# The up projection as seven products of quarters, and the second sequence's statistics, scales and normalising earlier

## The edit

From the third sequence on, two chunks of the up projection (even and odd) are one pair: a product of 2x2 quarters (hidden chunk by row half, over the two feature halves) written as seven products instead of eight. Each of the seven has 2 feature blocks x (high, low) = 4 matmuls of 256 columns. Five sums of row halves come from `sz_hi`/`sz_lo`, which the seven products of keys and values already have; four sums of sign quarters are made once, on GpSimd in the second sequence, and kept in DRAM. Products 1, 6, 7, 4 add up in one region X, whose state is copied out scaled (`snapshot`, ScalarE) after products 1, 6 and 7; VectorE joins such a copy with regions Y or Z (`join_*`). Relu then reads `full` from SBUF once. The first pair's products stand between the products of keys and values; query 0 stands ahead of the last two down chunks. Per pair the ring holds four groups (three of 256 KB, one of 128 KB), reloaded when their last product is done. In the second sequence the statistics move from chunk 6 to chunk 4, the scales' store and spread from 10/11 to 8/9, the normalising from chunks 12-15 to 10-13.

```diff
+PRODUCT_GROUP = {1: (0, 0), 2: (0, 2), 5: (1, 0), 6: (1, 2), 4: (2, 0), 3: (2, 2), 7: (3, 0)}
+LAST_OF_GROUP = (2, 6, 3, 7)
+PAIRS = 8
...
+            def next_group(b, j, g):
+                sp.wait_ge(up_mm, up_done(b, LAST_OF_GROUP[g], j))
+                up_group((j + 1) % PAIRS, g)
...
+                    if j == 4 and not last:
+                        sp.wait_ge(roots_due, b + 3)
+                        load_cols(b)
+                        store_scales(b)
...
+            def up_sums(j):
...
+                nc.gpsimd.tensor_tensor(t1, b12, b11, ALU.subtract).then_inc(up_sum_set, 1)
+                nc.gpsimd.tensor_tensor(t3, b22, b12, ALU.subtract).then_inc(up_sum_set, 1)
...
+            def snapshot(b, j, i):
...
+                nc.scalar.activation(snap[:, i - 1, :], X, ACT.Copy,
+                                     scale=uscale_c[:, c:c + 1]).then_inc(snapped, 1)
...
+                nc.scalar.activation(hid_hi[:, c % HID_SLOTS, :], full[:, c % 2, :], ACT.Relu).then_inc(relu_set, 1)
...
+            def join(b, j, c, rows, region, i):
+                nc.vector.scalar_tensor_tensor(out=rows(full[:, c % 2, :]), in0=region,
+                                               scalar=uscale_c[:, c:c + 1], in1=snap[:, i - 1, :], op0=ALU.mult,
+                                               op1=ALU.add).then_inc(joined, 1)
...
+                for j in range(PAIRS):
+                    if j:
+                        join_22(b, j)
+                        behind_join(base, b, j, last)
+                    join_12(b, j)
+                    summed_lo(b, 2 * j)
+                    summed_lo(b, 2 * j + 1)
+                    if j + 1 < PAIRS:
+                        join_11(b, j + 1)
+                    behind_split(base, b, j, last)
...
+            def up_product(b, p, j):
+
+                group, at = PRODUCT_GROUP[p]
+                if p in (1, 5, 7, 4):
+                    pe.wait_ge(up_in[group], b * 128 + (16 * j - 192))
+                if p == 1 and j:
+                    pe.wait_ge(copied, b * PAIRS + (j - 2 * PAIRS))
+                if p == 5 and j:
+                    pe.wait_ge(joined, joined_12(b, j - 1))
+                if p == 6:
+                    pe.wait_ge(snapped, snap_done(b, j, 1))
+                if p == 7:
+                    pe.wait_ge(snapped, snap_done(b, j, 2))
+                if p == 4:
+                    pe.wait_ge(snapped, snap_done(b, j, 3))
+                if p == 3:
+                    pe.wait_ge(joined, joined_22(b, j))
+                region = X if p in (1, 6, 7, 4) else Y if p in (5, 3) else Z
+                for k in range(2):
+                    sign = up_ring[:, group, at + k, :]
...
+                    mm(region, sign, hi, start=(p in (1, 5, 2) and k == 0), stop=False, skip_group_check=True)
+                    last = mm(region, sign, lo, start=False, stop=(k == 1), skip_group_check=True)
+                last.then_inc(up_mm, 1)
...
+            def sequence(b):
+                keys_values_7(b)
+                for j in range(1, PAIRS):
+                    even, odd = 2 * j - 2, 2 * j - 1
+                    up_product(b, 6, j)
...
+                    down_half(b, even, (0, 1))
+                    up_product(b, 7, j)
+                    down_half(b, even, (2, 3))
+                    if j < PAIRS - 1:
+                        down_half(b, odd, (0, 1))
+                    up_product(b, 4, j)
+                    up_product(b, 3, j)
+                    if j == PAIRS - 1:
+                        down_half(b, odd, (0, 1))
+                    down_half(b, odd, (2, 3))
...
+                    if j + 1 < PAIRS:
+                        up_product(b, 1, j + 1)
+                        up_product(b, 2, j + 1)
+                        up_product(b, 5, j + 1)
+                pe.wait_ge(a_set, b + 1)
+                query(0)
+                for c in (H - 2, H - 1):
+                    down_half(b, c, (0, 1))
+                    down_half(b, c, (2, 3))
```

More of the change, by code:

```diff
@@ L409, in _, with load_cols, store_scales, spread_scales @@
             down_raw(H - 1)
[L411 to L423, removed]
+            def load_cols(b):
+                sp.dma_start(xz[:], x_cols[b + 1].rearrange("k p s -> p k s")).then_inc(x_in, 16)
+            def store_scales(b):
+                sp.wait_ge(stats_set, b + 1)
+                sp.dma_start(row_scales[b + 1], nxt[:, 0:2, :]).then_inc(scales_out, 16)
+            def spread_scales(b):
+                sp.wait_ge(scales_out, b * 16 + 16)
+                sp.dma_start(kvb[:, 0].rearrange("p a d -> p (a d)"),
+                             row_scales[b + 1].rearrange("p a r -> (p a r)").partition_broadcast(P)
+                             ).then_inc(row_scales_in, 16)
+            def load_residual(b):
+                sp.dma_start(res[:], x[b].rearrange("(r p) d -> p r d", p=P)).then_inc(res_in, 16)
+            def store_out(b):
+                for r in range(R):
+                    sp.wait_ge(out_set, b * R + (r + 1))
+                    sp.dma_start(out[b].rearrange("(r p) d -> r p d", p=P)[r], res[:, r, :]).then_inc(out_dma, 16)
+            def plain_sequence(b, first):
                 if first:
@@ L473, in sequence @@
                             raw_quarter(1, 2 * (c - 7) + 1)
[L474 to L499, removed]
+                        if c == 8:
+                            store_scales(b)
+                        if c == 9:
+                            spread_scales(b)
+                store_out(b)
+            def sequence(b, last):
+                sp.wait_ge(out_dma, b * (16 * R))
+                load_residual(b)
+                for g in (0, 1, 3, 2):
+                    next_group(b, 0, g)
+                next_group(b, 1, 0)
+                for j in range(1, PAIRS):
+                    more = not last or j < PAIRS - 1
+                    for g in (1, 3):
+                        if more:
+                            next_group(b, j, g)
+                    if not last or 2 * j - 2 < KEEP:
+                        next_down(b, 2 * j - 2)
+                    if more:
+                        next_group(b, j, 2)
+                    if j == 5 and not last:
+                        spread_scales(b)
+                    if not last or 2 * j - 1 < KEEP:
+                        next_down(b, 2 * j - 1)
+                    if j + 1 < PAIRS and (not last or j + 1 < PAIRS - 1):
+                        next_group(b, j + 1, 0)
+                    if j in (1, 2) and not last:
+                        for r in (2 * j - 2, 2 * j - 1):
+                            sp.dma_start(xz[:, r, :], x[b + 1].rearrange("(r p) d -> r p d", p=P)[r]
+                                         ).then_inc(x_rows_in, 16)
+                    if j == 4 and not last:
+                        sp.wait_ge(roots_due, b + 3)
+                        load_cols(b)
+                        store_scales(b)
+                if not last:
+                    next_down(b, H - 2)
+                    next_down(b, H - 1)
+                store_out(b)
@@ L500, in _ @@
+            plain_sequence(0, True)
+            plain_sequence(1, False)
             with sp.Fori(2, LAST) as b:
-                sequence(b, False, False)
-            sequence(LAST, False, True)
+                sequence(b, False)
+            sequence(LAST, True)
             sp.wait_ge(out_dma, NB * R * 16)
@@ L603, in _ @@
                 late_split(n)
+            up_sums(0)
             for n in range(R):
                 turn(1, n, True)
-            pool.wait_ge(t_lo_set, 8)
-            row_quarters(1)
+            pool.wait_ge(acc_set, 2)
+            for j in range(1, PAIRS):
+                up_sums(j)
+            pool.wait_ge(t_lo_set, 7)
+            row_quarters(1, True)
             with pool.Fori(2, LAST) as b:
@@ L725, in scaled_q @@
                 for dst in (full[:, q % FULL_SLOTS, :], hid_hi[:, q, :]):
-                    last = nc.scalar.activation(dst, banks[4 + q][:], ACT.Identity, scale=acol[:, 0, q:q + 1],
+                    last = nc.scalar.activation(dst, banks[BANK_OF[q]][:], ACT.Identity, scale=acol[:, 0, q:q + 1],
                                                 bias=acol[:, 1, q:q + 1])
                 last.then_inc(q_set, 1)
[L730 to L748, removed]
-                else:
-                    norms(b, 0, False)
-                    norms(b, 1, False)
-                    norms(b, 2, False)
@@ new lines, in plain_sequence @@
+            def plain_sequence(b, first):
+                for n in range(R):
+                    if first and n == 0:
+                        transposed_hi(2, banks[4])
+                        transposed_hi(3, banks[5])
+                    norms(b, n, True)
+                    if first and n < 2:
+                        sign_up(2 * n)
+                        sign_up(2 * n + 1)
+                    if first and n == 2:
+                        sign_down(0)
+                        sign_down(1)
```

(188 more changed lines are left out.)

356 lines of the change are left out of this document (236 added, 120 removed).

## The program it belongs to

```python
def layernorm(x):  m = x.mean(-1); return (x - m) / sqrt(x.var(-1) + 1e-5)

xn = layernorm(x)                                     # x: 8 sequences x 512 rows x 512 features
# attention branch (its own layernorm with gamma, beta on top)
q, k, v = split(layernorm(xn) * gamma + beta) @ W_in + b_in
k, v = rotary(k, 256), rotary(v, 256)
a = 0.5 * sum_over_rows(k / |k| * v / |v|) + 0.5      # one factor per feature
attn = (a * q) @ W_out + b_out + xn
# feed-forward branch
hidden = relu(einsum('bsd,hd->bsh', xn, sign(up_weight)) * up_scale)          # 2048 hidden features
ffn = einsum('bsh,dh->bsd', hidden, sign(down_weight)) * down_scale * output_scale
out = x + attn + ffn
```

## Where the time went without the edit

| | |
|---|---|
| time, median of 3 runs | 825.64 us (825.29 to 827.24) |
| the profiled execution: its time, and its span | 827.16 us, 825.4 us |
| granted TensorE clock, mean | 1.00 of full speed |
| PE (matmul) busy | 818.3 us, 99% |
| PEld (weight load) busy | 674.4 us, 82% |
| DVE (VectorE) busy | 572.8 us, 69% |
| ACT (ScalarE) busy | 320.5 us, 39% |
| POOL (GpSimd) busy | 145.3 us, 18% |
| DMA engines busy | 43.8%, 139 GB/s |

### One profiled run, no edit

How to read it: one execution, slowest core, us unless ns; L and a number is a source line. 1 busy time by engine, 2 the same in 40 slices (tenths; PEclk the granted TensorE clock), 3 DMA queues, 4 the chain that set the end, 5 groups by cost and what they waited for, 6 DMA issues and landing times.

```text
span 825.4 us, 11505 instructions
## 1 busy us (share of the span) xinstructions
PE 818.3 (99%) x3630; PEld 674.4 (82%) x3630; DVE 572.8 (69%) x1067; ACT 320.5 (39%) x601; POOL 145.3 (18%) x162
## 2 busy tenths in 40 slices
PE   8999999999999999999999999999999999999998
PEld 6788888888888888888888888888888888888886
DVE  7965776689685685957859578695686856776423
ACT  5575333543443333433424335143341432424332
POOL 2468003002030020400203002130021201121000
PEclk9999999999999999999999999999999999999999
DMA  8377517463136632265223662346512555114511
GB/s 283 103 268 264 208 56 289 122 220 105 52 116 193 176 104 96 98 190 174 78 102 116 189 168 61 102 140 191 168 48 89 185 170 165 51 64 130 145 32 52
DMA packets 62716, 114.78 MB, mean 139 GB/s; under 512 B 7904, under 2 KB 8032, under 8 KB 62688
## 3 DMA queue, kind: packets, MB, share of 16 engines
q1 hardware_dynamic: 62688, 114.43, 43.8%
HBM read 97.60 MB, written 16.81 MB: 139 GB/s over the span
## 4 chain that ended last, share of the span: by engine, by line
PE 97%; DVE 2%; DMA 0%; SPq 0%; ACT 0%; issue 0%
PE bank L1350 14%; PE bank L1351 14%; PE bank L1364 14%; PE bank L1365 14%; PE bank L1233 8%; PE bank L1232 8%; PE bank L1231 8%; PE bank L1288 5%; PE bank L1290 5%; PE bank L1289 5%; PE bank L1372 1%; DVE win_lo L899 1%; PE bank L1245 0%; DMA res<-in_w_in 0%; PE bank L1238 0%; DVE zt_lo L892 0%
## 5 line engine op out<-in xcount | busy, mean ns | idle before, releaser
L1350 PE MATMUL bank<-zt_hi,up_ring 128*128 128x512 f32 x480 | 187.7, 391 | 0.0
L1351 PE MATMUL bank<-zt_lo,up_ring 128*128 128x512 f32 x480 | 186.9, 389 | 0.0
L1042 DVE TENSOR_TENSOR hid_lo<-full,hid_hi 128x512 fp32r<-128x512 f32 x128 | 94.4, 742 | 124.8 <-ACT hid_hi L713 124.5
L712 ACT ACTIVATE full<-bank,uscale_c 128x512 f32<-128x512 f32 x128 | 88.1, 688 | 230.5 <-PE bank L1351 230.1
L1364 PE MATMUL bank<-down_ring,hid_hi 128*128 128x512 f32 x416 | 161.9, 389 | 0.0
L1365 PE MATMUL bank<-down_ring,hid_lo 128*128 128x512 f32 x416 | 161.9, 389 | 0.0
L1351 PEld LDWEIGHTS bank<-zt_lo,up_ring 128*128 128x128 f32 x480 | 90.1, 188 | 18.5
L1350 PEld LDWEIGHTS bank<-zt_hi,up_ring 128*128 128x128 f32 x480 | 90.1, 188 | 18.5
L699 ACT ACTIVATE junk<-kvb 128x512 bf16<-128x512 f32 x64 | 40.4, 631 | 164.0 <-DVE kvb L922 134.7
L1364 PEld LDWEIGHTS bank<-down_ring,hid_hi 128*128 128x128 f32 x416 | 78.1, 188 | 17.0 <-DVE hid_lo L1042 0.8
L1365 PEld LDWEIGHTS bank<-down_ring,hid_lo 128*128 128x128 f32 x416 | 78.1, 188 | 16.0
(11 more groups left out here) (190 smaller groups left out, 1441.5 us busy)
## 6 DMA issues: line engine op xcount, KB each, us to landing
up_ring<-up_store SPq DMA_DIRECT2D x108, 256.0 KB, 2.6
down_ring<-down_store SPq DMA_DIRECT2D x96, 256.0 KB, 2.6
res<-in_x SPq DMA_DIRECT2D x8, 1024.0 KB, 5.4
out<-res SPq DMA_DIRECT2D x32, 256.0 KB, 2.0
xz<-in_x_cols SPq DMA_DIRECT2D x6, 1024.0 KB, 5.5
xz<-in_up SPq DMA_DIRECT2D x16, 256.0 KB, 3.9
xz<-in_down SPq DMA_DIRECT2D x14, 256.0 KB, 4.4
kvb<-in_x SPq DMA_DIRECT2D x14, 256.0 KB, 3.5
```

Of the source, the lines that this page charges most:

```text
L712: nc.scalar.activation(full[:, c % FULL_SLOTS, :], bank[:], ACT.Relu, scale=uscale_c[:, c:c + 1])
L1042: nc.vector.tensor_tensor(hid_lo[:, c % HID_SLOTS, :], full[:, c % FULL_SLOTS, :], hid_hi[:, c % HID_SLOTS, :].bitcast(F32), ALU.subtract) ...
L1350: mm(bank[:], sign[:, k, :], zt_hi[:, k, :], start=(k == 0), stop=False)
L1351: last = mm(bank[:], sign[:, k, :], zt_lo[:, k, :], start=False, stop=(k == K - 1))
```

## Measured

The edit cost 2.4% of the run time.

The kernel became slower. The ratio of the times is 1.0242 (95% interval 1.0207 to 1.0276).

A forecast was written before the change was run, and what follows sets the result against it. TensorE was taken to bound the kernel: 825.6 us before, minus 13 for cheaper up-projection matmuls in six sequences, plus 3 for stalls, gives 815.6. Predicted 815.5 us, range 803 to 829.

The forecast's parts named there:

- The second sequence stays bound by PE: no change.: Second sequence, up projection still in whole chunks: TensorE stays the bound, so its time was taken as unchanged.
- I allow 0.5 us a sequence: Six sequences with seven products: allowance for TensorE stalls from the new waits, 0.5 us each, 3 us in all.
- the last pairs: End of a sequence: two normalising passes of 1.15 us around a join, 7.3 us of VectorE in a 7.0 us pair.
- pair 4's queue: Pair 4: the queue stops for the scales and delays the ring, whose groups must land within 6 us.
- The pitch of a 256-column matmul, estimated at 0.12 us: Up projection from the third sequence: 224 matmuls 0.12 us apart, 2.2 us saved a sequence, 13 us over six.
- a weight load hidden behind it: Up projection: a weight load of 0.097 us lies below the 0.12 us between matmul starts, so it shouldn't bind.
- The strongest way to the other side: Weight load not wholly hidden: pitch 0.14 us, up projection 31.4 us, kernel 843 us with stalls; slower overall given 0.22.
- The durations of the joins and copies, estimated at 0.42 us: Per pair, three VectorE joins and four 256-column ScalarE copies, each about 0.42 us by interpolation.
- 10 us of VectorE work added a sequence: VectorE in a sequence with seven products: 10 us of added work on 71 of 100.
- The earlier places of statistics, scales and normalising, counted as nothing: Second sequence: the prediction gave these moves no term of their own; it took that sequence as unchanged.

## Review

### Why the prediction was wrong

The forecast was 815.5 us, a gain; measured were 846.0 us, 20.4 us more than before. The main cause of the slowdown: in the second sequence the queue that issues all DMAs waited 47.8 us for the new sums of signs that GpSimd makes there (16 to 19 of them at a place where it would have waited for VectorE anyway), so that the refills of the up ring, the weights' quarters and the scales came late. That sequence grew from 102.5 to 115.6 us. With the same subtractions and stores, but made from constants so that nothing waits for them, it took 104.3 us, and the kernel 832.2 instead of 846.0: 13.8 of the 20.4 us. Those 832.2 us are still no gain and lie outside the forecast. The rest of the miss is the stalls of the six later sequences, which took back more than the matmuls gave.

- **"The second sequence stays bound by PE: no change."** This is the first step that failed. It asked whether TensorE's work changes there, and TensorE's work did not. It did not ask what a new wait in the DMA queue holds back. The loss in parts, by the gaps between matmul starts beyond 0.227 us: down projections that waited for VectorE's low part 7.5 us, up projections that waited for the ring 3.1 us, and the matmuls behind the longest of these gaps 1.5 us. That last part is the clock: from 190 to 200 us the granted clock was 0.83 in the mean, and after the wait of 3.55 us the next seven matmuls started 0.59 us and then six times about 0.43 us apart instead of 0.227, the lower of the two levels (1.2 GHz). With nothing left out and only the queue's wait moved behind each step's refills, the ring's part went, and the kernel took 840.7 us: 5.2 of the 13.8 us. The queue's wait itself stayed there, at 44.4 us.
- **"I allow 0.5 us a sequence" for stalls.** This is the second step that failed, a term that was mis-sized: the six sequences together lost 4.6 us where the matmuls alone give back 13, so the stalls were 17.6 us, 2.9 a sequence. Against the 3 us allowed that is an error of 14.6 us, as large as that of the second sequence, 13.1. The forecast looked for stalls behind the last pairs and in pair 4's queue. It was right about the normalising behind pair 6, and missed the residual behind pair 2. Each was a place of about 1 us: VectorE did this work ahead of a join for which TensorE and ScalarE waited. Behind pair 6 the normalising had itself waited for the load of the scales, 0.86 to 1.46 us in the five loop sequences. With the residual behind pair 2 and the normalising between the joins of pairs 6 and 7 cut to a few columns, and the sums' waits gone as well, the kernel took 823.7 us, 8.5 less than without the waits alone. What the remaining 1.5 us a sequence are was not settled; waits of up to 0.4 us for late ring groups and for VectorE at the products of keys and values are part of it, and the 512-column matmuls of the down projection, which started 0.230 us apart there and 0.227 before, another 0.4 us.
- **The pitch of a 256-column matmul, estimated at 0.12 us, and a weight load hidden behind it.** This held: 0.12 us in the trace (271.61 to 271.74 us and the like; 0.119 in the mean where nothing waited), 2.2 to 2.4 us less of matmul time in a sequence. The strongest way to the other side, a pitch of 0.14 us, gave nearly the measured time (843 us) for a reason that did not occur. The Trainium skill, "TensorE: Matmul & The Clock Gate", section "Back-to-back issue gap", lists 262 cycles for 256 columns, at 2.4 GHz an estimated 0.109 us for a single gap; this trace has 0.12, so the measurement decides.
- **The durations of the joins and copies, estimated at 0.42 us, and 10 us of VectorE work added a sequence.** Between the two rows named, 0.283 us for 128 columns and 0.738 for 512, 256 columns come to 0.435 us. Measured were 0.48 us for a join and 0.47 for a copy; VectorE's busy time in a loop sequence went from 71 of 100 us to 79 of 101. The step from busy time to no stall is what misled: a pair has enough VectorE time in sum, but the join stands behind other work in program order.
- **The earlier places of statistics, scales and normalising, counted as nothing.** With the sums' waits gone they made no difference in the second sequence (104.3 us with, 104.2 without). With the waits there, putting them back gave 846.8 us, 0.8 more than the changed kernel and within the spread of its executions, so no effect of theirs is shown.

### What to carry to other kernels

When a change gives an idle engine new work, write down every queue that will wait for its result and everything that stands behind that wait in program order. A wait in the one queue that issues all loads is paid by every consumer of those loads. Where the result itself needs a load from behind the wait, the two hold each other up, but breaking that circle alone gave back less than half here (5.2 of 13.8 us). For a chain from TensorE over VectorE and ScalarE back to TensorE, count the longest piece of unrelated work that stands directly ahead of a link, with the loads that this work waits for, and not the busy share.

### What the runs showed of the hardware that had not been expected

A VectorE addition of two SBUF operands of 128x512, the second half of the residual, took 1.67 us at 270.05 us. Of the 32 such additions in the changed kernel six took 1.66 or 1.67 us, the one behind pair 2 in each of the six later sequences, and the other 26 took 0.69; before the change all 32 took 0.69. At each of the six, GpSimd's multiplication into `turned` was running; VectorE's own multiplication two operations earlier had released it. The first of them:

```profile
269.69 1.48 POOL L659 TENSOR_TENSOR turned<-prod,rot 128x512 f32<-128x512 f32 x1 [3.60 <-DVE prod L1173]
```

The Trainium skill, "SBUF — State Buffer", section "SBUF: two separate sides", has a VectorE operation with two SBUF inputs and a GpSimd operation that reads SBUF exclude one another for a whole instruction. The trace agrees in the main: the addition ended 0.55 us after GpSimd's operation, a little less than the 0.69 it takes alone. In the run with the residual cut to 16 columns the addition there still took 1.21 us and ended 0.04 us after GpSimd's operation, where another VectorE operation on two SBUF tiles of 128x16 took 0.19:

```profile
258.19 1.28 POOL L658 TENSOR_TENSOR turned<-prod,rot 128x512 f32<-128x512 f32 x1 [3.60 <-DVE prod L1170]
258.30 1.21 DVE L1255 TENSOR_TENSOR res<-res,bout_bc 128x16 f32<-128x16 f32 x1
```

In the changed kernel a join waited behind this place: of the 2.9 us of VectorE's work between the two joins around it, about 1 us is this contention. No run took the residual away from there while keeping it whole, so what that alone would give back is open.

The clock fell on a wait much shorter than the stage: 3.55 us of idle TensorE were followed by 3.2 us at the lower level, in a kernel whose mean granted clock is 0.998.
